# Products with a zero matrix in TensorE's waits, by a table, in a two-block transformer kernel

## What was changed

A float16 matrix of zeros is set at the start. The table has one letter for each of the 1099 steps of twelve kinds that follow the constants; 311 letters are not `a`, and two products for each letter past `a` make 2806 products in all. They stand at the head of the step: zeros as the weights, the float16 identity as the 128 columns that stream. Where the step opens a bank, they go to that bank, which it has already waited for, and its own first product overwrites them; in the two steps that add on to a bank (`a_sum`, `c_sum`), they add zero to it. The step's waits for operands come behind them. Waits for a free bank come, in some steps, before waits for operands where they came after. No step changes its place.

```diff
@@ -121,6 +121,23 @@
 )
 
 
+WARM = (
+    "caaamdacaacagaaaaaccaacaaabafnccfaaaaabbceabaaacaaacaadaaaaaaaebkaajaaaaaeaaaaaaaaaaaaaaaaaecbaacaaabaabaaac"
...
+)
+WARMED = ("c_sum", "a_sum", "b_turn", "b_a", "b_b", "b_c", "b_down", "sh_up", "a_value", "m_turn", "m_rank", "de_up")
+WARM_STEP = 2
+
+
 def build(nc, t, out):
     B, T, D = t["x"].shape
     TT = T // P
@@ -215,6 +232,7 @@
 
         ident = sb("ident", [P, P])
         identh = sb("identh", [P, P], F16)
+        zeroh = sb("zeroh", [P, P], F16)
         before = sb("before", [P, P])
         ones = sb("ones", [P, P])
         NTHR = MOST * T // P
@@ -480,6 +498,9 @@
             name, *args = chain[c].pop(0)
             plan.append((name, tuple(args)))
         assert not any(chain.values())
+        ready_at = plan.index(("ready", ("B",)))
+        warmed = [st for i, st in enumerate(plan) if st[0] in WARMED and i > ready_at and not (st[0] == "c_sum" and st[1][1] == 0)]
+        warm = {st: WARM_STEP * (ord(c) - ord("a")) for st, c in zip(warmed, WARM or "a" * len(warmed), strict=True)}
 
         units, unit_at, block_no, block_key = [], {}, {}, []
         for name, args in plan:
@@ -809,6 +830,7 @@
                 if s != "A":
                     return
                 pool.memset(identh[:], 0.0).then_inc(s_cons0, 1)
+                pool.memset(zeroh[:], 0.0).then_inc(s_cons0, 1)
                 pool.memset(ones[:], 1.0).then_inc(s_cons0, 1)
                 pool.memset(before[:], 1.0).then_inc(s_cons0, 1)
                 for m in run.values():
@@ -816,7 +838,7 @@
                 pool.memset(within[:], 1.0).then_inc(s_cons0, 1)
                 pool.iota(thr_i, pattern=[[P, NTHR]], base=0, channel_multiplier=0).then_inc(s_cons0, 1)
                 pool.iota(blk_i, pattern=[[1, NBT * MOST_BLOCKS]], base=0, channel_multiplier=0).then_inc(s_cons0, 1)
-                wt.wait_ge(s_cons0, 9 + len(run))
+                wt.wait_ge(s_cons0, 10 + len(run))
                 for m in run.values():
                     pool.memset(m[:, :, 0:1], 0.0).then_inc(s_cons, 1)
                 pool.memset(within[:, :, 0:1], 0.0).then_inc(s_cons, 1)
@@ -902,6 +924,10 @@
                 done[0] += 1
                 ins.then_inc(s_filled, 1)
 
+            def keep_warm(step, o, begun=False):
+                for _ in range(warm.get(step, 0)):
+                    pe.matmul(o[:, 0:P], zeroh[:], identh[:], start=not begun, stop=not begun)
+
             def product(o, hi, lo, xh, xl):
                 pe.matmul(o, hi, xh, start=True, stop=False)
                 pe.matmul(o, hi, xl, start=False, stop=False)
@@ -935,13 +961,16 @@
 
             def a_value(b, k):
                 h, f = divmod(k, EF)
+                o = fill(f"A{b}.v{k}")
+                keep_warm(("a_value", (b, k)), o)
                 U.wait_empty(wt, f"A{b}.ln{h}")
-                filled(f"A{b}.v{k}", pe.matmul(fill(f"A{b}.v{k}"), Wv[:, f, :], half(normA, h), start=True, stop=True))
+                filled(f"A{b}.v{k}", pe.matmul(o, Wv[:, f, :], half(normA, h), start=True, stop=True))
 
             def a_sum(b, k):
                 h, f = divmod(k, EF)
                 if f == 0:
                     U.wait_bank_free(wt, f"A{b}.o{h}")
+                keep_warm(("a_sum", (b, k)), bank[A_BANKS[1]], begun=f > 0)
                 wt.wait_ge(a_qsd.sem, a_qsd.at(b, k + 1))
                 for j in range(TH):
                     rows = slice(j * P, (j + 1) * P)
@@ -981,6 +1010,8 @@
                 filled(n, pe.matmul(fill(n, rows=BC), Wbc[:], half(xs, h), start=True, stop=True))
 
             def c_sum(b, n):
+                if n > 0:
+                    keep_warm(("c_sum", (b, n)), bank[C_BANKS[0]], begun=True)
                 wt.wait_ge(c_prod.sem, c_prod.at(b, n + 1))
                 for h in range(NH):
                     if n == 0:
@@ -1003,6 +1034,7 @@
 
             def m_turn(q, i, h):
                 o = fill(f"p{q}.{i}.{h}")
+                keep_warm(("m_turn", (q, i, h)), o)
                 for j in range(h * TH, (h + 1) * TH):
                     wt.wait_ge(m_normed.sem, m_normed.at(JOBS_BEFORE[q] + i, j + 1))
                     last = pe.transpose(o[:, (j % TH) * P:(j % TH + 1) * P], xn[:, j % TH, :], ident[:])
@@ -1018,8 +1050,9 @@
                 filled(f"lg{q}.{i}", last)
 
             def m_rank(q):
+                o = fill(f"rk{q}")
+                keep_warm(("m_rank", (q,)), o)
                 wt.wait_ge(chosen_in, q + 1)
-                o = fill(f"rk{q}")
                 n = E * JT[q]
                 pe.matmul(o[:, 0:n], before[:], chosen_f[:, 0:n], start=True, stop=False)
                 pe.matmul(o[:, 0:n], ones[:], earlier_f[:, 0:n], start=False, stop=True)
@@ -1027,8 +1060,10 @@
 
             def rows_turned(q, k):
                 m = block_no[q, k]
+                o = fill(f"xT{q}.{k}", NB)
+                keep_warm(("b_turn", (q, k)), o)
+                o = o.bitcast(F16)
                 wt.wait_ge(xg_in[m % RX], 16 * (m // RX + 1))
-                o = fill(f"xT{q}.{k}", NB).bitcast(F16)
                 for part in range(2):
                     for i in range(NBT):
                         c = part * NB + i * P
@@ -1037,9 +1072,10 @@
 
             def up_products(q, k, name, parts):
                 s, m = JOBS[q][0], block_no[q, k]
+                o = fill(f"{name}{q}.{k}", rows=CHUNKS[s][parts[0][1]][1])
+                keep_warm((f"b_{name}", (q, k)), bank[U.bank(f"{name}{q}.{k}")])
                 wt.wait_ge(w13_in[m % RWL], 16 * NBT * (m // RWL + 1))
                 U.wait_empty(wt, f"xT{q}.{k}")
-                o = fill(f"{name}{q}.{k}", rows=CHUNKS[s][parts[0][1]][1])
                 for i, (v, c) in enumerate(parts):
                     f = slice(CHUNKS[s][c][0], CHUNKS[s][c][0] + CHUNKS[s][c][1])
                     for j in range(NBT):
@@ -1051,9 +1087,10 @@
             def down_product(q, k):
                 s, n = JOBS[q][0], unit_at["b", (q, k)]
                 m = block_no[q, k]
+                o = fill(f"y{q}.{k}", NB)
+                keep_warm(("b_down", (q, k)), o)
                 wt.wait_ge(w2_in[m % RWL], 16 * NBT * (m // RWL + 1))
                 U.wait_empty(wt, f"c{q}.{k}")
-                o = fill(f"y{q}.{k}", NB)
                 for j in range(NBT):
                     for c, (_, rows) in enumerate(CHUNKS[s]):
                         at = c * NB + j * P
@@ -1088,10 +1125,12 @@
             def dense_up(b, i):
                 e, h = divmod(i, NH)
                 f = slice(e * P, (e + 1) * P)
-                wt.wait_ge(d_in, 16 * 3)
-                U.wait_empty(wt, f"dp{b}.{h}")
                 for name, n in (("da", "W1_1"), ("db", "W3_1")):
                     o = fill(f"{name}{b}.{i}")
+                    if name == "da":
+                        keep_warm(("de_up", (b, i)), o)
+                        wt.wait_ge(d_in, 16 * 3)
+                        U.wait_empty(wt, f"dp{b}.{h}")
                     filled(f"{name}{b}.{i}", pe.matmul(o, dense_w[n][:, f], half(dense_t, h), start=True, stop=True))
 
             def dense_down(b, i):
@@ -1109,9 +1148,11 @@
                 f = slice(e * P, (e + 1) * P)
                 turned = f"dp{b}.{h}" if b in DENSE else f"p{JOB['D', b]}.{PART['D', b]}.{h}"
                 source = dense_t if b in DENSE else xnT[:]
-                U.wait_empty(wt, turned)
                 for name, n in (("sa", "W1_1"), ("sb", "W3_1")):
                     o = fill(f"{name}{b}.{i}")
+                    if name == "sa":
+                        keep_warm(("sh_up", (b, i)), o)
+                        U.wait_empty(wt, turned)
                     filled(f"{name}{b}.{i}", pe.matmul(o, Wsh[n][:, f], half(source, h), start=True, stop=True))
 
             def shared_down(b, i):
```

More of the change, by code:

```diff
@@ L121 @@
 )
+WARM = (
+    "caaamdacaacagaaaaaccaacaaabafnccfaaaaabbceabaaacaaacaadaaaaaaaebkaajaaaaaeaaaaaaaaaaaaaaaaaecbaacaaabaabaaac"
+    "acaaaaaaabaaaaaaaaaaababaacaaaaaaaaaaaaaaaaaaaaabaaaaacaaaaaaaaaaaaaaaaaaaaaaaaaaaaaeaaaaaaaaaaaaaaaaaaaaaaa"
+    "aaaaaadaabaaaaaaaaaaaaaaaaaaaaaaaaaaaancacaaaaaaaaaaaacaaaagaaaaaaaaiaaacafabgbaaaaabaaacaacaaaahaaaaaaaaaaa"
+    "adcaahaaaaaaaaaeaaaaaaaaaaaaajaadcaaaabaaaaaaabaabacaaaaaaaafaaaaaaaaaaaaaaaaaaaaaacfaccaaaaaaaaaaalccakbaaa"
+    "abnapaaaaaajacaajadaaeahacaaaaabaagaacaaaabhacaaaaaeaaadaaaaaacaaaaabaabaaeaaaaeacaagcaaaaaaaaaaacaaabdcaaaa"
+    "aaaaabaaaaaaaaaaaaaaaaaaaaoadaaaaahaaafaaaaaabaaadaaabaaaagaehdaaaaaaaaalbnfacaaeaaaaadadcaaaaaaaaaaaaaaaoab"
+    "ccaiadabdaabcpbaaaaeacbdafacbgaaabaaaanaccgaagdaajaaaajahaakahfgflbkaacdbaobbbcaacadaaaaeaamaaaicaaadaacaaaa"
+    "aaaaaaaaaaeabeaaaancqaapaaaacafaaaaaaimeccfaaaaaaecaaabdaaaeaaaaaaaaakabadabaaaaabaaaaabhabaaaaabhaababachea"
+    "aiegaooblaaaaaaaaacaaaadcbacaaadacafaljaaahdguaaaaadaaaaacanaafaabaabcbabdbaabjacdiaaklrjaamaajgkafaaaaaaaca"
+    "acjadncaafnbcajbaabbaccabephjaaaakaaaakaaaaaaaaaambaaaaaaaaaaaaanchaaacobfabaaaibaehaaaaaabaaaalcaaaaaaaaaaa"
+    "aabadbaaaacaaaaaaaa"
+)
```

(2 more changed lines are left out.)

## The computation

```python
def _L0_attn_ref(x, ...):       # state (16 heads, 8, 8) over 1024 tokens
    def step(state, inp):
        qt, kt, vt, dt = inp
        state = state * dt[..., None] + kt[..., None] * vt[:, :, None, :]
        out_t = jnp.einsum('bhe,bhef->bhf', qt, state)
        return (state, out_t)
    ...
    return y @ o_w.T
def _L0_ffn_ref(x, ...):        # 8 experts, hidden 352, top 2
    h = jax.nn.silu(jnp.einsum('td,ehd->teh', xt, W1)) * jnp.einsum('td,ehd->teh', xt, W3)
    out = jnp.einsum('teh,edh->ted', h, W2)
    ...
def _L1_attn_ref(u, ...):       # state-space model, 128 x 16 states over 1024 tokens
    def step(h, ins):
        dA_t, dBx_t, C_t = ins
        h = dA_t * h + dBx_t
        y = jnp.einsum('bdn,bn->bd', h, C_t)
        return (h, y)
    ...
def _L1_ffn_ref(x, ...):        # 8 experts of 128, top 2, and 2 shared experts
    ...
x = x + _L0_attn_ref(_layernorm(x, axis=-1), ...)
x = x + _L0_ffn_ref(_layernorm(x, axis=-1), ...)
x = x + _L1_attn_ref(_layernorm(x, axis=-1), ...)
x = x + _L1_ffn_ref(_layernorm(x, axis=-1), ...)
```

## Baseline

| what | before |
| --- | --- |
| median of 3 runs | 1691.7 us (1677.32 to 1693.56) |
| profiled execution, its own time | 1693.6 us |
| its span | 1691.5 us |
| PE (TensorE products) busy | 1368.8 us, 81% |
| DVE (VectorE) busy | 1357.3 us, 80% |
| ACT (ScalarE) busy | 945.0 us, 56% |
| POOL (GpSimd) busy | 922.5 us, 55% |
| TensorE's mean granted clock | 0.921 of full speed |
| DMA moved | 361.56 MB, mean 214 GB/s |
| chain that ended last | issue 13%; PE 12%; DVE 7%; DMA 6%; POOL 6%; ACT 5% |

### Profiler output for the unedited kernel

The page is one execution under the profiler, slowest core; times in us unless marked ns, Lnnn a source line. Parts: engine busy times, 40 slices in busy tenths (PEclk is TensorE's granted clock), DMA queues, the critical chain, the costliest instruction groups (busy, mean ns, idle before and its releaser), DMA issues.

```text
span 1691.5 us, 28754 instructions
## 1 busy us (share of the span) xinstructions
PE 1368.8 (81%) x9192; PEld 921.5 (54%) x9192; DVE 1357.3 (80%) x2194; ACT 945.0 (56%) x1667; POOL 922.5 (55%) x544
## 2 busy tenths in 40 slices
PE   6777999998899859988796578789577766857688
PEld 2453778765676546765564436556335532544365
DVE  6897887889997969859994987689699588667946
ACT  2313455467657736676546665675655763576551
POOL 1104041872732873638788768610588567754676
PEclk9997999999999989998998689899889987978899
DMA  8903365858984858878887878998588779887953
GB/s 273 255 17 100 107 184 165 208 172 284 276 248 140 265 180 282 244 209 267 238 220 172 244 238 227 296 294 286 167 267 233 166 212 280 215 222 213 290 124 69
DMA packets 293903, 361.56 MB, mean 214 GB/s; under 512 B 33753, under 2 KB 234361, under 8 KB 293497
## 3 DMA queue, kind: packets, MB, share of 16 engines
q1 hardware_dynamic: 251512, 328.12, 63.4%
q0 software_dynamic: 42240, 31.61, 10.4%
HBM read 306.09 MB, written 55.50 MB: 214 GB/s over the span
## 4 chain that ended last, share of the span: by engine, by line
issue 13%; PE 12%; DVE 7%; DMA 6%; POOL 6%; ACT 5%; SPq 2%; POOLq 0%; DVEq 0%; ACTq 0%
POOL x L883 4%; DMA arena_c<-bc_rows 2%; DMA xg<-rows 2%; PE bank L988 2%; POOL rows L864 2%; PE bank L1095 1%; DMA x<-outs,slot_idx 1%; PE bank L1115 1%; DVE arena_c L1505 1%; DVE arena_c L1519 1%; PE bank L1060 1%; DVE arena_c L1514 1%; DMA rows<-xrow,slot_idx 1%; PE bank L1035 1%; PE bank L1104 1%
## 5 line engine op out<-in xcount | busy, mean ns | idle before, releaser
L883 POOL DMA_INDIRECT x<-outs,slot_idx x240 | 478.8, 1995 | 178.7 <-issue 86.9
L864 POOL DMA_INDIRECT rows<-xrow,slot_idx x240 | 358.9, 1495 | 243.8 <-ACT xrow L1224 92.4
L988 PE MATMUL bank<-arena_c,ident 128*128 128x512 f32 x512 | 274.3, 666 | 70.9 <-DVE arena_c L1505 70.8
L1519 DVE TENSOR_TENSOR_SCAN arena_c<-arena_c 128x1024 f32<-128x1024 f32 x128 | 295.4, 2309 | 0.9
L906 PE MATMUL bank<-xT_ring,mix 128*128 128x128 f16 (+1 forms) x1296 | 244.6, 226 | 51.6 <-DVE mix L1689 16.1
L908 PE MATMUL bank<-xT_ring,mix 128*128 128x128 f16 (+1 forms) x1296 | 244.1, 226 | 0.0
L907 PE MATMUL bank<-xT_ring,mix 128*128 128x128 f16 (+1 forms) x1296 | 244.0, 226 | 0.0
L1060 PE MATMUL bank<-mix 128*128 128x128 f32 (+1 forms) x1296 | 182.3, 285 | 34.6 <-ACT yrow L1322 24.6
L1060 PEld LDWEIGHTS bank<-mix 128*128 128x128 f32 (+1 forms) x1296 | 166.1, 197 | 69.9 <-issue 64.4
L906 PEld LDWEIGHTS bank<-xT_ring,mix 128*128 128x128 f16 (+1 forms) x1296 | 140.5, 108 | 95.8 <-issue 66.6
L988 PEld LDWEIGHTS bank<-arena_c,ident 128*128 128x128 f32 x512 | 98.6, 211 | 169.4 <-DVE arena_c L1505 87.5
(11 more groups left out here) (225 smaller groups left out, 2330.9 us busy)
## 6 DMA issues: line engine op xcount, KB each, us to landing
arena_c<-bc_rows SPq DMA_DIRECT2D x256, 512.0 KB, 5.8
mix<-weights_B SPq DMA_DIRECT2D x168, 352.0 KB
mix<-weights_B SPq DMA_DIRECT2D x168, 192.0 KB
xg<-rows SPq DMA_DIRECT2D x156, 129.0 KB, 4.1
outs<-yrow SPq DMA_DIRECT2D x156, 128.0 KB
mix<-weights_D SPq DMA_DIRECT2D x144, 128.0 KB
mix<-weights_D SPq DMA_DIRECT2D x144, 64.0 KB
rows<-mix SPq DMA_DIRECT2D x3, 2580.0 KB, 14.1
```

The costliest lines, as they stand in the source:

```text
L864: pool.indirect_dma_start(out=xs_d[q % ROW_SETS], out_offset=bass.IndirectOffsetOnAxis(ap=slot_idx[:, q % RJ, c, j:j + 1], axis=0), in_=xr ...
L883: pool.indirect_dma_start(out=x[:, b, j, :], out_offset=None, in_=y_d[q], in_offset=bass.IndirectOffsetOnAxis(ap=slot_idx[:, q % RJ, c, i ...
L988: last = pe.matmul(bank[C_BANKS[h]][:], ident[:], half(hb[:, n % RR, :], h), start=(n == 0), stop=(n == NS - 1))
L1519: dve.tensor_tensor_scan(hb[:, n % RR, :], dA[:, n % RDA, :], hb[:, n % RR, :], 0.0, ALU.mult, ALU.add).then_inc(c_scan.sem, 1)
```

## Timing with the edit

Run time went down by 0.7%.

The changed kernel took 1676.49 us (median of 20 runs, 1670.46 to 1684.3), the kernel before 1690.28 us (median of 20 runs). The ratio is 0.993, with a 95% interval from 0.9915 to 0.9945. The gain is 13.8 us by the medians and some 12 us by the ratio, which goes by means: a real gain, and a small one. One of the 20 runs before took 2027.1 us and is not in the ratio. The profiled execution of the changed kernel was one of its fastest, 1670.46 us with a span of 1668.3 us, so the two traces stand 23 us apart where the medians stand 14 apart.

The account below looks back on a forecast made before the run. No engine was taken to bound the whole; the change acts on TensorE's clock. 1691.7 - 23 + 5 gave near 1673 us, put at 1670 because a faster TensorE releases VectorE and ScalarE sooner; range 1632 to 1700.

Parts of the forecast that it names:

- the 1% that was given the best chance: Whole kernel: faster by over 1% was given 0.54, within 1% 0.32, slower by over 1% 0.14.
- The clock and the work it touches: Whole kernel: TensorE busy in perhaps half of 267 us at half speed; the table reaches two thirds, a gain of 45 us.
- the 267 us at the low clock: Whole kernel: TensorE's time at half speed, estimated from its mean clock of 0.921 over 1692 us.
- About half passes to the end: Whole kernel: about half of TensorE's saved time shortens the run, 23 us, as VectorE and DMA limit state-space stretches.
- The cost: Whole kernel: 2806 products, about 160 us, go into 323 us idle; a twentieth outlasting waits is 8 us, 5 taken.
- The way to the other side: Whole kernel: waits move from the table's places, 40 us of products delay TensorE, clock rises little; slower by over 1%: 0.14.
- 1712 us: Whole kernel: forecast time if a quarter of the products, 40 us, runs where TensorE has work and the clock rises little.

## Afterwards

### Why the prediction was right on the time and partly wrong on the reason

The forecast was 1670 us in a range from 1632 to 1700, from a kernel of 1691.7 us; 1676.5 us were measured, with a ratio of 0.993 to the kernel before (0.9915 to 0.9945). Faster was right, though by less than the 1% that was given the best chance, and by 12 to 14 us where 22 were forecast. That the time lies well inside the range is in part luck, since the gain came from other places than the sum had it. (Stretches are named by the times of the trace of before, and are bounded by the same products in every trace.)

**The clock and the work it touches: right in size, by two misses that offset each other.** The forecast took TensorE to be busy in half of the 267 us at the low clock, the table to reach two thirds of it, and got 45 us less work. In the trace of before, products were busy in 190 us of that time, 70%; the low clock fell by half, to 137 us, with 94 us of the kernel's own products left in it. Half of the difference is 48 us.

**"About half passes to the end": wrong.** This is the step that failed. It spread the saving evenly over the kernel, on the ground that VectorE and DMA release TensorE in the rest. What a faster product is worth is decided place by place. From 126 to 160 us the clock was 0.75, VectorE waited 7.4 us for TensorE, and the full clock made the stretch 6.3 us shorter; with only the 252 products before 243 us the kernel reached a ratio of 0.9926 (0.9897 to 0.9955), no less gain than the whole change has. The other 2554 products took some 100 us of low clock away and alone gave 0.996 (0.9931 to 0.9989), and the largest step that repeats in their trace is not due to the clock.

**A gain that the forecast did not have.** From 860 to 906 us zeros outlast their waits at full clock and move VectorE against four gathers of GpSimd. In the three kernels without zeros there these took 18.3 to 18.4 us together, two of them 5.13 and 7.44 us; in the changed kernel they took 10.9 us, those two 2.37 and 2.17 us, and the stretch, which ends on GpSimd, is 7.6 us shorter. With 54 products at five places there, and none elsewhere, it is 9.9 us shorter and the kernel has a ratio of 0.9969 (0.9939 to 0.9999). That the zeros shorten the gathers is shown; that VectorE's short waits are what lets them through is argued, since in the changed kernel only one of the two has a pause of VectorE in it.

**The cost: of the right kind, too small.** The forecast gave 5 us for zeros that outlast their waits. In four stretches with a full clock, with a fifth of the products (608), the cost alone is some 7 us (9.7 us longer, against 2.3 us with no products). From 906 to 974 us the changed kernel and the one with only the zeros after 243 us, with 224 zeros there, took 5.5 and 5.1 us longer than before, the four with none 0.4 to 1.5 us: some 4 us more. Twice the products raise the clock to 0.974 and slow the kernel by 3.9%. The way to the other side that the forecast named, zeros running where TensorE has work, is thus real; the change has few enough of them to stay clear of it. Its 1712 us, for a quarter of the products run in vain, count only half of their 40 us, without saying why; of the second 608 products, 34 us of work, 27 us lengthened the four stretches.

**The main cause of the measured gain** is a few places and not the mean clock. 17 of the 311 places, with 134 of the 2806 products, gave a ratio of 0.9904 (0.9873 to 0.9935), while the mean clock rose only from 0.917 to 0.925, against 0.955 with all of them. Of their gain the traces show 6.3 us from a stretch that TensorE bounded at a clock of 0.75, and some 7 us, counted from 850 to 974 us, from GpSimd's gathers.

In the changed kernel the 6.3 us are all there. Of the gathers' 7.6 us it keeps only 0.5 by 974 us. From 850 to 1120 us the changed kernel and the one with only the zeros after 243 us are 6.6 and 7.6 us shorter than before, the two without zeros there 3.2 and 3.5 us, and the two with the five places alone 8.7 and 9.3 us, each by one trace. So some 3 to 4 us of the gathers' gain seem to reach further in the changed kernel. That 6.3 and 7.6 us come to the 13.8 us between the medians is chance and no proof.

The other 294 places bring nothing that the runs could tell from zero: what the clock gives there and what their overruns cost are of one size. That they cancel is an inference from the sum; it was not shown place by place. The new order of the waits for banks brings nothing (ratio 0.9999 with no products, 0.9968 to 1.0031).

### What to carry to other kernels

The mean clock is not what to work on: look for the stretches where the clock is low and another engine waits for TensorE, and keep TensorE busy just ahead of those alone. A filler that outlasts its wait is paid for where the clock is already full, so it should be left out of stretches that run at full clock, unless a run shows, as one did here, that the delay helps another engine. Where a gain doesn't lie where its mechanism would put it, compare the same stretch in traces of several variants: steps that repeat to a tenth of a microsecond (6.3 us, 7.6 us) are effects, and those that move without cause (31 to 45 us) are chance. Follow an effect to a later mark, too: of the 7.6 us, 0.5 us were left 70 us on.

### What the runs showed of the hardware

**GpSimd's indirect transfers are shorter where VectorE pauses.** In the trace of before, 258 of the 480 found VectorE busy all through their first 0.9 us; they took 2.06 us on average and up to 9.52 us. The 114 that found it idle for half of that or more took 1.34 us on average and at most 1.82 us. The kernel with twice the zeros, where VectorE idles 56 us more, has the shortest sum for them, 798.8 us against 837.6. No run took VectorE's instructions themselves away, so it is shown that a pause goes with a short transfer, and that zeros which delay VectorE made two long transfers short (5.13 and 7.44 us to 2.37 and 2.17 us), but not which instructions block, nor that the pause alone does it: the one of 2.17 us ran under a busy VectorE. The Trainium skill, in "SBUF — State Buffer", section "SBUF: two separate sides", says that VectorE and GpSimd share a pair of ports as an exclusive lock, and that descriptors for transfers from GpSimd's queue can't be written while VectorE runs an instruction in a two-port mode. The long transfers here look like such stalls, but VectorE ran only tensor_tensor, scans and scalar_tensor_tensor while the 7.44 us gather stood. The same page of the Trainium skill, in its section "Who interferes with whom", has `tensor_tensor` without a two-port mode and, as an inference, not stalling the generation of descriptors, though with both inputs in SBUF it contends with GpSimd's reads. The 7.44 us gather stood through 2.3 us of tensor_tensor alone, between scans, which doesn't fit the inference; these transfers also read their indices from SBUF, and no run here separates the two.

**Runs of one kernel differ by chance in that queue.** The stretch from 590 to 635 us took 45.0 us before the change, 35.2 us with it, and 30.9 to 41.8 us in the six other kernels, and it holds the longest scatters. Two of these, which differ only in 54 products that come some 210 us later, took 41.7 and 33.5 us. The kernel before took from 1669 to 1699 us in 23 runs on one chip. A single trace against a single trace, 23 us apart here, overstated the gain of 12 to 14 us by two thirds or more.
